# Alternating V/Q and K projection jobs in the two attention phases of a four-phase kernel

### What is the reference?

```python
def _L0_xattn_ref(x, context, Wq, Wk, Wv, Wo, bo):
    ...
    q = heads(x @ Wq)          # 16 heads of 64, 100 queries
    k = heads(context @ Wk)    # 361 keys, context width 192
    v = heads(context @ Wv)
    scores = jnp.einsum('bhid,bhjd->bhij', q, k) * scale
    attn = jax.nn.softmax(scores, axis=-1)
    out = jnp.einsum('bhij,bhjd->bhid', attn, v)
    ...
    return out @ Wo + bo
...
x = x + _L0_xattn_ref(_layernorm(x, axis=-1), ctx_768, ...)
x = x + _L0_ffn_ref(_layernorm(x, axis=-1), ...)
x = x + _L1_xattn_ref(_layernorm(x, axis=-1), ctx_768, ..., mask_1x1xSxS2_bk0)
x = x + _L1_ffn_ref(_layernorm(x, axis=-1), ...)
```

### What does the change do?

The jobs now alternate: V and Q jobs in the even half steps, K jobs in the odd ones. The x transpose moves to half step 5 and the output to half step 7, each ahead of the job of its half step. The low part of K7, whose job is in the last half step, is written at the end of the body. TensorE's scores wait for K6 ahead of the first heads and for K7 ahead of the last two.

```diff
-O_STEP, XT_STEP = 5, 4
+O_STEP, XT_STEP = 7, 5
...
-        JOBS = [("k", j) for j in range(K_JOBS)] + [("q", j) for j in range(Q_JOBS)] + [("v", j) for j in range(V_JOBS)]
+        OTHERS = [("v", 0), ("v", 1), ("v", 2), ("v", 3), ("q", 0), ("q", 1), ("v", 4), ("v", 5)]
+        JOBS = [job for j in range(K_JOBS) for job in (OTHERS[j], ("k", j))]
+        SPLIT_JOBS = [job for job in JOBS if job[0] != "v"]
         PER_BODY = len(JOBS) + 2
 
         def step_slots(s, project, output):
 
-            out = [JOBS[s]] if project else []
+            out = []
             if output and s == O_STEP:
                 out.append(("o", 0))
             if project and s == XT_STEP:
                 out.append(("xt", 0))
+            if project:
+                out.append(JOBS[s])
             return out
...
-                    at = JOBS.index(slot)
+                    at = SPLIT_JOBS.index(slot)
                     dve.wait_ge(hi_done, hi_per_batch * n + at + 1)
...
                             if s == LN_STEPS[3] and second_ln:
                                 layernorm_apply2(b + 1)
+                    if kind != "last":
+                        job(b + 1, 1 - par, JOBS[-1], kind, b)
...
-                    if slot == ("k", 0):
+                    if slot == JOBS[0]:
                         pe.wait_ge(c_los, n + 1)
                         pe.wait_ge(c_ready, n + 1)
...
                     if h0 == 0:
                         wait_projected(pe, b, ("q", Q_JOBS - 1))
+                        wait_projected(pe, b, ("k", K_JOBS - 2))
+                    if h0 == HEADS - 2:
+                        wait_projected(pe, b, ("k", K_JOBS - 1))
```

### What does the profiler show before the change?

The page is one execution under the profiler, slowest core; times in us unless marked ns, Lnnn a source line. Parts: engine busy times, 40 slices in busy tenths (PEclk is TensorE's granted clock), DMA queues, the critical chain, the costliest instruction groups (busy, mean ns, idle before and its releaser), DMA issues. The chain is left out here.

```text
span 3477.6 us, 78732 instructions
## 1 busy us (share of the span) xinstructions
PE 2825.9 (81%) x25545; PEld 1843.3 (53%) x25546; DVE 1967.5 (57%) x5006; ACT 1595.3 (46%) x4199; POOL 1087.7 (31%) x1909
## 2 busy tenths in 40 slices
PE   6999899899899821698999859888888888888646
PEld 3665566566566611465666435555556555555422
DVE  4666666666666657322222345666666666666497
ACT  4555455454455422433333344555554554555233
POOL 3333333333333300122222233333333333333212
PEclk9999999999999955799999779999999999999765
DMA  2000000000000053200000420000000000000201
GB/s 73 16 20 13 14 19 13 14 20 13 13 19 15 5 169 110 66 30 26 28 28 29 149 88 15 15 14 19 13 13 15 19 13 13 15 18 9 68 0 38
DMA packets 80236, 111.71 MB, mean 32 GB/s; under 512 B 9066, under 2 KB 66362, under 8 KB 79626
## 3 DMA queue, kind: packets, MB, share of 16 engines
q1 hardware_dynamic: 74666, 95.48, 8.8%
q0 software_dynamic: 5472, 14.95, 1.4%
HBM read 86.54 MB, written 23.86 MB: 32 GB/s over the span
## 5 line engine op out<-in xcount | busy, mean ns | idle before, releaser
L326 POOL TENSOR_SCALAR att_probs<-att_probs,att_rinv 100x361 f32<-100x361 f32 x1024 | 577.1, 576 | 1350.2 <-DVE att_rinv L532 1347.1
L538 DVE COPY att_pt<-att_ptps 128x300 f32<-128x300 f32 x1024 | 433.1, 464 | 335.6 <-PE att_ptps L697 334.6
L432 ACT ACTIVATE att_probs<-att_masked,att_negmax 100x361 f32<-100x361 f32 x512 | 301.5, 590 | 473.0 <-DVE att_negmax L524 470.9
L432 ACT ACTIVATE att_probs<-att_score,att_negmax 100x361 f32<-100x361 f32 x512 | 283.1, 558 | 393.6 <-DVE att_negmax L527 393.6
L524 DVE CUSTOM_DVE_ANT_0 att_masked<-att_score,att_maskb 100x361 f32<-100x361 f32 x512 | 252.7, 532 | 252.1 <-PE att_score L688 249.0
L715 PE MATMUL att_av<-att_pt,att_v 128*64 128x100 f32 (+1 forms) x6144 | 379.1, 258 | 3.0 <-DVE att_pt L538 2.8
L527 DVE TENSOR_REDUCE att_negmax<-att_score 100x2 f32<-100x722 f32 x256 | 231.8, 906 | 227.3 <-PE att_score L688 227.3
L648 PE MATMUL att_ring<-att_c_hi,att_wkv_hi 128*128 128x361 f16 x512 | 170.6, 333 | 230.1 <-DVE att_k_lo L508 204.3
L697 PE MATMUL att_ptps<-att_ident,att_probs 100*128 100x100 f32 x3072 | 353.0, 250 | 3.2 <-POOL att_probs L326 2.6
L715 PEld LDWEIGHTS att_av<-att_pt,att_v 128*64 128x64 f32 (+1 forms) x6144 | 278.6, 137 | 142.6 <-issue 136.6
L697 PEld LDWEIGHTS att_ptps<-att_ident,att_probs 100*128 100x128 f32 x3072 | 310.4, 141 | 54.2 <-POOL att_probs L326 6.2
(11 more groups left out here) (280 smaller groups left out, 6746.5 us busy)
## 6 DMA issues: line engine op xcount, KB each, us to landing
route_w_stage<-in_moe_w SPq DMA_DIRECT2D x64, 316.0 KB, 3.4
att_c_main<-in_ctx_main SPq DMA_DIRECT2D x64, 180.5 KB, 2.6
att_c_rem<-in_ctx_rem SPq DMA_DIRECT2D x64, 180.5 KB, 2.6
rows<-att_out SPq DMA_DIRECT2D x64, 100.0 KB
sum_y<-moe_y SPq DMA_DIRECT2D x10, 640.0 KB, 9.6
att_x<-in_x SPq DMA_DIRECT2D x32, 100.0 KB
route_x<-rows SPq DMA_DIRECT2D x5, 640.0 KB, 5.6
moe_xn<-route_xn SPq DMA_DIRECT2D x5, 640.0 KB, 3.8
```

What stands on the lines that cost most here:

```text
L326: nc.gpsimd.tensor_scalar(probs[:, h % 4, 0:KEYS], probs[:, h % 4, 0:KEYS], rinv[:, h:h + 1], 1.0, ALU.mult, ALU.mult).then_inc(norm_done, 1)
L432: nc.scalar.activation(probs[:, h % 4, 0:KEYS], src, ACT.Exp, scale=sign, bias=negmax[:, h:h + 1], accum_out=rowsum[:, h:h + 1]).then_inc( ...
L538: nc.vector.tensor_copy(pt_sb[:, h % PT_RING, :], pt_ps[h % 2][:, 0:KEY_TILES * SEQ]).then_inc(pt_done, 1)
```

### What were the times without the change?

| what | value |
|---|---|
| time, median of 3 | 3476.72 us (3474.73 to 3477.69) |
| profiled execution | 3479.92 us, span 3477.6 us |
| PE, DVE, ACT, POOL busy, share of the span | 81%, 57%, 46%, 31% |
| PE busy, stretch 300 to 700 us (first attention) | 361.19 of 400 us, granted clock 0.98 |
| PE busy, stretch 2400 to 2800 us (second attention) | 351.55 of 400 us, granted clock 0.99 |
| DVE busy in the two stretches | 248.11 and 249.08 us |
| K low part L508, one | 524 ns |
| row maximum of two heads, first attention L527 | 906 ns |

### What did the forecast say?

TensorE was taken to bound both attention phases, idling only for ring banks awaiting K low parts. Savings of 78 and 105 us, together 183 us, gave about 3294 us; 3300 us was predicted, range 3265 to 3365.

### What happened to the run time?

New time over old: 0.9476, so faster.

| | before | after |
|---|---|---|
| time, median | 3477.07 us (3474.73 to 3477.69, 4 runs) | 3294.82 us (3291.94 to 3296.56, 4 runs) |
| ratio, 95% interval | | 0.9476 [0.946, 0.9493] |
| span of the profiled execution | 3477.6 us | 3290.1 us |
| PE busy in the whole span | 2825.9 us | 2774.9 us |

The kernel is 182 us faster. TensorE executes the same number of matmuls (25545 recorded in both), and still its busy time falls by 51 us: a first sign that more than waiting has gone.

What follows compares the result with a forecast made beforehand.

Steps and rivals of the forecast that it cites:

- TensorE bounds both attention phases and idles only at the ring: Both attentions: all TensorE idle time is waiting for a ring bank VectorE has not emptied, 3.5 and 4.4 us per batch.
- Two new waits: Each batch of both attentions: Q job 0 waits about 0.7 us and K job 2 about 0.3 us, 1.0 us together.
- Q job 0 would wait 0.7 us for the output sum: Q job 0 takes the output job's bank, whose sum is read behind step 8's row maximum: about 0.7 us.
- K job 2 0.3 us for V job 2's evacuation: K job 2 takes V job 2's bank, which ScalarE frees behind two exponentials: about 0.3 us.
- The first attention's saving of 2.5 us per batch, 78 us: First attention: 31 batches each lose 3.5 us of waits and gain 1.0 us of new ones, 78 us saved.
- The second attention's saving of 3.4 us per batch, 105 us: Second attention: 31 batches each lose 4.4 us of waits and gain 1.0 us of new ones, 105 us saved.
- the total of 3294 us: Whole kernel: 78 and 105 us saved, together 183 us, to about 3294 us.
- the 3300 us given: Whole kernel: 3300 us put down because some unseen waits may replace a part of the saving.
- the last K low part delays a row maximum by 0.5 us: First row maximum of a batch: about 0.5 us late, absorbed by two microseconds of slack before the next scores.
- The way to a slower kernel: Late evacuations and low parts hold TensorE 0.7 us in eight half-step pairs, 5.6 us per batch, about 3575 us; slower 0.03.

### Why the total came out right, and two terms behind it did not

**The main cause** is that TensorE no longer waits for a ring bank behind VectorE's K low parts. Its ring waits fell from 102 to 28 us in the first attention and from 136 to 66 us in the second, 144 us of the 182. With the alternation of the jobs alone, the x transpose and the output left at their old places, the kernel took 3303.8 us against 3478.0; with only those two moved and the K jobs still back to back, 3447.7 us. So it is the order of the jobs. In the first attention a part of the saving may have come another way: with the alternation VectorE's last step of the layer norm also went from 1.58 to 0.41 us per batch (last section). Its share was not measured by itself. In the second attention that step took 0.40 us before, and the waits fell by 70 us there all the same.

**A second cause was not in the prediction: TensorE's clock.** The kernel before lost about 32 us to stretches at half clock (0.50, the 1.2 GHz level) that began inside or behind the waits, in batches that took 38.4 and 39.6 us instead of 36.9 and 37.9. With the two longest waits filled by useless matmuls, and nothing else changed, these batches vanished and the kernel took 3446.0 us. After the change the clock stays at 1.00 in both attention phases. From the first output sum of a phase to its last, the filled waits were worth 17 us in the first attention (1134.4 to 1117.3 us) and 14 us in the second (1164.8 to 1150.9).

**Step by step.**

- That TensorE bounds both attention phases and idles only at the ring was right: the waits left after the change are ring waits as well.
- Two new waits were forecast, 1.0 us per batch together. That Q job 0 would wait 0.7 us for the output sum, and K job 2 0.3 us for V job 2's evacuation, was right in the first attention: 0.7 and 0.26 us. In the second the same 1.0 us per batch was used, and there it failed: both waits measured 0.95 us, with small ones for low parts beside them; all ring waits of the phase are 66 / 31 = 2.1 us per batch. The output sum stands there behind two masked reductions and their accumulator reads (L528) in place of the one row maximum. V job 2's evacuation is late from further ahead: the reductions of its half step begin 1.72 us behind their first score matmul, against 0.70 us for the row maximum in the first attention, because the low part of the head outputs and one more layer norm step (L500, 0.40 us), which only the second attention has, stand ahead of them on VectorE; the exponentials and the evacuation follow. The prediction read this wait from rows of the first attention alone.
- The first attention's saving of 2.5 us per batch, 78 us, was too small: the periods fell from 36.9 to 33.9 us even without a half-clock stretch, and the phase lost 104 us between its first and last output sum. Of that, waits are 74 us and the clock 17. The rest, about 0.4 us per batch, fits the way waits are shown: one is counted from the modelled end of the last matmul. For a K matmul this lies 0.32 us behind its start while the next starts after 0.15; of the six transposes in the row at 496.24 each takes 0.25 and the next starts after some 0.09. So each of the three waits saved would cost some 0.17 us more than the table says. This is an estimate that no run tested, and in the second attention it does not close the sum.
- The second attention's saving of 3.4 us per batch, 105 us, was too large: the phase lost 81 us, 14 of them the clock's. The mis-sized term is the new waits, 2.1 us where 1.0 was put.
- So the total of 3294 us, and the 3300 us given, met 3294.8 us because two errors cancelled: too little in the first attention, with the clock left out, and too much in the second.
- That the last K low part delays a row maximum by 0.5 us and is absorbed was right: 0.46 us, and no wait of TensorE behind it.
- The way to a slower kernel, eight waits of 0.7 us per batch (its sum comes to 3579 us rather than the 3575 put down), did not come: only the half steps beside the x transpose and the output wait noticeably, because elsewhere a bank is asked for again two half steps later.

The parity matters as well. With K jobs in even half steps and the others in odd ones the kernel took 3428.6 us: the low parts then stand behind two probability copies and an inversion on VectorE, V job 2 waited 1.4 and 1.9 us in the two phases, and the half-clock stretches came back (granted clock 0.95 in a stretch of the second attention).

### What carries over to other kernels?

When a small ring of banks feeds an engine that never stops, ask for each bank which engine empties it, and behind which of that engine's other work; then alternate jobs with different evacuators and place each where its evacuator is free. Size a new wait in each phase by that phase's own rows. A wait of the bounding TensorE can cost twice, since its clock may fall with it: compare the periods of single batches, and where there are two kinds, read the granted clock inside the longer.

### What did the runs show of the hardware that was not expected?

- Idle gaps of TensorE cost clock while the engine was about 90% busy: the granted clock of the stretch from 300 to 700 us was 0.98 before, with waits up to 1.3 us, and 1.00 with waits filled to at most 0.6 us, though the filled kernel does more work. After the change two waits of 1.0 us per batch in the second attention left it at 1.00. One half-clock stretch lengthened a batch by 1.5 us in the first attention and 1.7 us in the second. Why it fell in some batches and not in their equals was not tried.
- The layer norm's last step on VectorE, 100x256 from and to SBUF, took 1583 ns (median) in the first attention before, and 412 ns after. Before, it began at 491.86 us, just behind GpSimd's normalisation of two heads (491.72, 1.12 us), and ended at 493.44; after, it began at 490.28, ahead of GpSimd's (490.45), which then took 1.22 us. In the kernel with the opposite parity it began 0.14 us behind GpSimd and took 1.58 us again. The Trainium skill, "SBUF — State Buffer", section "SBUF: two separate sides", says that VectorE, in some of its operations, and GpSimd take a shared port pair as an exclusive lock, which goes to the one that starts first. The first attention agrees with that (before, GpSimd's next instruction ran from 492.80 to 493.30, and VectorE's step ended 0.14 us behind it), but the second does not: there, in the kernel before, the same step began at 2444.09 us, 0.37 us behind GpSimd's (2443.72, 1.22 us), and took 0.40 us. So the order of the starts alone does not decide, and what does stays open, as no run here moved that operation alone.

```profile
491.72 1.12 POOL L326 TENSOR_SCALAR att_probs<-att_probs,att_rinv 100x361 f32<-100x361 f32 x2 [0.27 <-DVE att_rinv L532]
...
491.86 1.58 DVE L486 TENSOR_SCALAR att_xn<-att_x,att_mv,att_rstd 100x256 f32<-100x256 f32 x1
...
494.75 0.33 PE L648 MATMUL att_ring<-att_c_hi,att_wkv_hi 128*128 128x361 f16 x1 [0.51 <-DVE att_k_lo L508]
...
490.28 0.41 DVE L490 TENSOR_SCALAR att_xn<-att_x,att_mv,att_rstd 100x256 f32<-100x256 f32 x1
...
2443.72 1.22 POOL L326 TENSOR_SCALAR att_probs<-att_probs,att_rinv 100x361 f32<-100x361 f32 x2
2444.09 0.40 DVE L486 TENSOR_SCALAR att_xn<-att_x,att_mv,att_rstd 100x256 f32<-100x256 f32 x1
```

The long step holds up the row maximum behind it, which began at 493.37 us although the scores ended at 492.18, and the low part behind that ended at 494.70; the K job that needed the bank had waited 0.51 us. In the first attention the step may thus have cost up to about 0.5 us of wait per batch at this place, an estimate from these rows.
